# Building the position factors of an S4D kernel from TensorE turns, with cosine and sine rows stacked on the 128 partitions

## The edit

The factor in l1 now has cosine rows on partitions 0 to 63 and sine rows on 64 to 127, one tile for each half, so that a product takes all 128 partitions and there are two for each j instead of four. The rates are split into three bf16 parts and transposed; TensorE multiplies them by ramps into PSUM (`turns`, `decay_exponents`), 16 groups of 8 rows, 512 columns each. VectorE rounds the turns, TensorE subtracts the rounded ones (`reduce_turns`), and ScalarE takes one sine straight from PSUM. The decays of the first two groups come ahead of all sines, those of the other 14 groups behind them. The imaginary coefficients are moved to the upper partitions by four DMAs for each chunk. GpSimd makes two of the coefficients' three products; the lower half of the factor is VectorE's and the upper half GpSimd's. Cut to its core:

```diff
+HALF1 = L1 // 2
+NFIRST = L0 + 1
 NJ = T // 2
 CJ = 6
 CHUNKS = [(j, min(CJ, NJ - j)) for j in range(0, NJ, CJ)]
 NCH = len(CHUNKS)
+GJS = 8
+GROUPS = [(jb, h) for jb in range(NJ // GJS) for h in range(2)]
+NGR = len(GROUPS)
+EARLY = 2
+PARTS = 4
+G_BUFS = 3
+E1_BLOCKS = 6
...
+        e1 = sb("e1", [P, 2, E1_BLOCKS * GJS, L1], stack=ea)
+        trig = sb("trig", [P, 2, NJ, HALF1], stack=ea)
+        g_s = [sb(f"g_s{n}", [P, 2, CJ, L0, NC], stack=ea) for n in range(G_BUFS)]
...
+            sp.dma_start(wkv[:, :, :], w_kv.rearrange("(k p) c -> p k c", p=P)).then_inc(wkv_loaded, 16)
+            sp.dma_start(rw_early, router_t.rearrange("(k p) e -> p k e", p=P)).then_inc(router_loaded, 16)
...
+            for c in range(NCH):
+                (j0, k), u = CHUNKS[c], c % G_BUFS
+                sp.wait_ge(coef_ready, 2 * c + 2)
+                if c >= G_BUFS:
+                    sp.wait_ge(positions_summed, 2 * (c - G_BUFS + 1))
+                for h in range(2):
+                    rows = slice(h * MODES, (h + 1) * MODES)
+                    sp.dma_start(g_s[u][0:MODES, h, 0:k, :, :], g_re[c % 2][rows, 0:k, :, :]).then_inc(coef_placed[c % 2], 16)
+                    sp.dma_start(g_s[u][MODES:P, h, 0:k, :, :], g_im[c % 2][rows, 0:k, :, :]).then_inc(coef_placed[c % 2], 16)
...
-            def turn_part(n):
-                js = slice(n * PJ, (n + 1) * PJ)
-                g.tensor_tensor(cos_t[:, js, PH_FIRST:NPH], bcast(sm["u"][:, js], 2, NRUN),
-                                bcast(steps[:, PH_FIRST:NPH], 1, PJ), ALU.mult).then_inc(turns_ready, 1)
...
+            def products(c):
+                (j0, k), u = CHUNKS[c], c % 2
                 js = slice(j0, j0 + k)
-                g.tensor_tensor(dec[:, js, :], bcast(sm["ar"][:, js], 2, L1),
-                                bcast(steps[:, NPH:NPH + L1], 1, k), ALU.mult).then_inc(exponents_ready, 1)
-            def powers(c):
-                (j0, k), u = CHUNKS[c], c % E1_BUFS
-                js = slice(j0, j0 + k)
-                pool.wait_ge(trig_ready, 3 * (part_of(c) + 2))
-                pool.wait_ge(decay_ready, batch_of(c) + 2)
-                if c >= E1_BUFS:
-                    pool.wait_ge(positions_summed, 2 * (c - E1_BUFS + 1))
-                hi, lo = slice(MID, L1), slice(0, MID)
-                run = cos_t[:, js, PH_RUN:NPH]
-                g.tensor_tensor(e1_re[u][:, 0:k, hi], run[:, :, 0:MID], dec[:, js, hi], ALU.mult).then_inc(e1_ready, 1)
-                g.tensor_tensor(e1_re[u][:, 0:k, lo], run[:, :, MID:0:-1], dec[:, js, lo], ALU.mult).then_inc(e1_ready, 1)
-                run = sin_t[:, js, PH_RUN:NPH]
-                g.tensor_tensor(e1_im[u][:, 0:k, hi], run[:, :, 0:MID], dec[:, js, hi], ALU.mult).then_inc(e1_ready, 1)
-                pool.wait_ge(neg_ready, c + 1)
-                g.tensor_tensor(e1_im[u][:, 0:k, lo], sin_neg[c % 2][:, 0:k, :], dec[:, js, lo], ALU.mult).then_inc(e1_ready, 1)
...
+                if c >= 2:
+                    pool.wait_ge(coef_ready, 2 * (c - 1))
+                g.tensor_tensor(k_re[u][:, 0:k, :, :], bcast(tab_sum[:, js, :], 3, NC), bcast(c_all[:, 1, js, :], 2, L0), ALU.mult)\
+                    .then_inc(k_ready, 1)
+                g.tensor_tensor(k_im[u][:, 0:k, :, :], bcast(tab_dif[:, js, :], 3, NC), bcast(c_all[:, 0, js, :], 2, L0), ALU.mult)\
+                    .then_inc(k_ready, 1)
+
+            def powers_hi(n):
+                h, js = group_js(n)
+                pool.wait_ge(hi_decayed, n + 1)
+                pool.wait_ge(trig_ready, n + 1)
+                hi = e1[:, h, e1_js(n), HALF1:L1]
+                g.tensor_tensor(hi, trig[:, h, js, :], hi, ALU.mult).then_inc(e1_hi_ready, 1)
+
+            pool.wait_ge(tables_ready, 2)
+            products(0)
+            for c in range(NCH):
+                for n in new_groups(c):
+                    powers_hi(n)
+                if c + 1 < NCH:
+                    products(c + 1)
...
+            def decay_hi(n):
+                h, js = group_js(n)
+                act.wait_ge(exps_made, 2 * n + 1)
+                e1_free(act, n)
+                a.activation(e1[:, h, e1_js(n), HALF1:L1], grown_hi(n), ACT.Exp).then_inc(hi_decayed, 1)
+
+            def decay_lo(n):
+                act.wait_ge(exps_made, 2 * n + 2)
+                a.activation(grown_lo(n), grown_lo(n), ACT.Exp).then_inc(lo_decayed, 1)
+
+            for n in range(EARLY):
+                decay_hi(n)
+                decay_lo(n)
+
+
+            act.wait_ge(const_set, PI_SET)
+            act.wait_ge(angle_ready, 1)
...
+
+            for n in range(NGR):
+                h, js = group_js(n)
+                act.wait_ge(turns_reduced, n + 1)
+                a.activation(trig[:, h, js, :], bank[4 + n % 2][:, :].rearrange("p (j m) -> p j m", m=HALF1), ACT.Sin,
+                             scale=TURN_IN).then_inc(trig_ready, 1)
+
+            def positions(c, h):
 
                 j0, k = CHUNKS[c]
                 dst = x_t[:, :, :, :].rearrange("p l c (h j) -> p (l c) h j", h=2)
+                act.wait_ge(positions_summed, 2 * c + h + 1)
+                a.activation(dst[:, :, h, j0:j0 + k], bank[h][:, 0:k * GCOLS].rearrange("p (i x) -> p x i", i=k),
+                             ACT.Copy).then_inc(positions_kept, 1)
+
...
+
+            for c in range(NCH):
+                ahead = list(new_groups(c + 1)) if c + 1 < NCH else []
                 for h in range(2):
...
+                    for n in ahead[h * len(ahead) // 2:(h + 1) * len(ahead) // 2]:
+                        decay_hi(n)
+                        decay_lo(n)
+                    positions(c, h)
...
+            def part(n):
+                return split[:, :, :, n, :]
+
+            def by_group(t):
+                return t[:, :, :].rearrange("p a (b j) -> p a b j", j=GJS)
+
+            dve.wait_ge(const_set, SPLIT_SET)
+            ch.link(v.tensor_copy(part(0), by_group(rates)))
+            ch.link(tt(by_group(rest), by_group(rates), part(0), ALU.subtract))
+            ch.link(v.tensor_copy(part(1), by_group(rest)))
+            ch.link(tt(by_group(rest), by_group(rest), part(1), ALU.subtract))
+            v.tensor_copy(part(2), by_group(rest)).then_inc(rates_split, 1)
...
+            v.tensor_copy(rate_dec[:, :, :, :, :].rearrange("p b h a n -> p (b h) a n"),
+                          bcast(rate_turned[:, 1, :, :, :].rearrange("p b h n -> p (b h) n"), 2, 2)).then_inc(rates_kept, 1)
+            tt(rate_turn[:, :, :, :, :].rearrange("p b h a n -> p (b h) a n"),
+               bcast(rate_turned[:, 0, :, :, :].rearrange("p b h n -> p (b h) n"), 2, 2),
+               bcast(bcast(quarter[:, :], 1, 4), 3, MODES), ALU.add).then_inc(rates_kept, 1)
...
             def fraction(n):
 
-                js = slice(n * PJ, (n + 1) * PJ)
-                dve.wait_ge(turns_ready, n + 1)
-                dve.wait_ge(angle_ready, n + 1)
-                ch.link(ts(whole, cos_t[:, js, PH_FIRST:NPH], ROUND, None, ALU.add))
-                if n >= FRAC_BUFS:
-                    dve.wait_ge(trig_ready, 3 * (n - FRAC_BUFS + 2))
-                stt(frac[n % FRAC_BUFS][:, :, :], whole, ROUND, cos_t[:, js, PH_FIRST:NPH], ALU.subtract, ALU.subtract)\
-                    .then_inc(angle_ready, 1)
+                dve.wait_ge(turns_made, n + 1)
+                if n >= 2:
+                    dve.wait_ge(turns_reduced, n - 1)
+                ts(whole[n % 2][:, :, :], bank[4 + n % 2][:, :].rearrange("p (j m) -> p j m", m=HALF1), ROUND, ROUND,
+                   ALU.add, ALU.subtract).then_inc(whole_ready, 1)
...
             def coefficients(c):
 
                 (j0, k), u = CHUNKS[c], c % 2
                 js = slice(j0, j0 + k)
-                def table(t):
-                    return bcast(t[:, js, :], 3, NC)
-                def channels(t):
-                    return bcast(t, 2, L0)
-                dve.wait_ge(angle_ready, min(c + 5, PHASE_PARTS + 1))
-                ch.mark(tt(both(k), table(tab_re), channels(c_sum[:, js, :]), ALU.mult))
-                n = ch.mark(tt(k_re[:, 0:k, :, :], table(tab_sum), channels(c_all[:, 1, js, :]), ALU.mult))
-                n2 = ch.mark(tt(k_im[:, 0:k, :, :], table(tab_dif), channels(c_all[:, 0, js, :]), ALU.mult))
+                ch.link(tt(both(k), bcast(tab_re[:, js, :], 3, NC), bcast(c_sum[:, js, :], 2, L0), ALU.mult))
                 if c >= 2:
-                    dve.wait_ge(positions_summed, 2 * (c - 1))
-                ch.wait(n)
-                tt(g_re[u][:, 0:k, :, :], both(k), k_re[:, 0:k, :, :], ALU.subtract).then_inc(coef_ready, 1)
-                ch.wait(n2)
-                tt(g_im[u][:, 0:k, :, :], k_im[:, 0:k, :, :], both(k), ALU.subtract).then_inc(coef_ready, 1)
+                    dve.wait_ge(coef_placed[u], 16 * 4 * (c // 2))
+                dve.wait_ge(k_ready, 2 * c + 2)
+                tt(g_re[u][:, 0:k, :, :], both(k), k_re[u][:, 0:k, :, :], ALU.subtract).then_inc(coef_ready, 1)
```

(244 more changed lines are left out.)

216 lines of the change are left out of this document (85 added, 131 removed).

## What the kernel has to compute

```python
def _s4d_kernel(log_dt, C, B, inv_A_real, A_imag, L):      # H=128 rows, N=64 modes, L=1024
    dt = jnp.exp(log_dt)
    A = -jnp.exp(inv_A_real) + 1j * A_imag
    dtA = A * dt[:, None]
    Cc = Bc[None, :, :] * Cc
    Cc = Cc * (jnp.exp(dtA) - 1.0) / A
    ell = jnp.arange(L, dtype=jnp.float32)
    V = jnp.exp(dtA[:, :, None] * ell)
    K = 2.0 * jnp.einsum('chn,hnl->chl', Cc, V).real
...
h = _L0_tok_ref(L0_tok_log_dt, x, ...)                     # the kernel K of each of 16 batches
h = h + _L0_attn_ref(_layernorm(h, axis=-1), ...)          # causal attention, 32 heads, 8 groups
h = h + _L0_ffn_ref(_layernorm(h, axis=-1), ...)           # router over 64 experts, top 8
```

## Baseline

| what | value |
|---|---|
| median of 3 runs | 240.22 us (240.14 to 264.97) |
| profiled execution | span 238.8 us on its slowest core (232.9 to 238.8 us over the cores) |
| PE busy | 183.0 us, 77% |
| VectorE (DVE) busy | 165.1 us, 69% |
| GpSimd (POOL) busy | 117.4 us, 49% |
| ScalarE (ACT) busy | 91.0 us, 38% |

### Its profile

One profiled execution on the slowest core, in us unless ns is written; L12 is line 12 of the kernel. 1 busy time (PEld: TensorE's weight loads), 2 busy tenths in 40 slices (PEclk: granted clock), 3 DMA queues, 4 the chain that ended last, 5 costly groups with the idle time before them and its releaser, 6 DMA issues.

```text
span 238.8 us, 3476 instructions; the slowest of 8 cores (232.9 to 238.8 us)
## 1 busy us (share of the span) xinstructions
PE 183.0 (77%) x1312; PEld 157.0 (66%) x1312; DVE 165.1 (69%) x315; ACT 91.0 (38%) x155; POOL 117.4 (49%) x106
## 2 busy tenths in 40 slices
PE   0290294069899999890599999279999989999974
PEld 0290294069899999890599999158775355588740
DVE  4799999405556640699846479995865888976882
ACT  4749652874323311461034044024235253112250
POOL 3783997099997720079108348300515841920000
PEclk9999999999999999998579999858999999999985
DMA  5880000000000000018601719919019100000004
GB/s 89 213 312 7 1 3 0 1 1 3 0 0 3 0 3 0 0 38 209 196 0 32 231 74 210 220 37 261 3 25 206 32 3 0 0 3 1 0 1 176
DMA packets 8736, 15.49 MB, mean 65 GB/s; under 512 B 3024, under 2 KB 4304, under 8 KB 8720
## 3 DMA queue, kind: packets, MB, share of 16 engines
q1 hardware_dynamic: 8720, 15.27, 24.6%
HBM read 11.08 MB, written 1.05 MB: 51 GB/s over the span
## 4 chain that ended last, share of the span: by engine, by line
PE 53%; DVE 21%; POOL 12%; issue 6%; DMA 3%; ACT 3%; SPq 1%; DVEq 0%; POOLq 0%; ACTq 0%
PE bank L1084 14%; PE bank L1114 4%; POOL dec L438 4%; DMA wkv<-w_kv 3%; DVE bvr L810 3%; PE bank L1106 3%; PE bank L1261 3%; PE bank L1262 2%; PE bank L1263 2%; DVE bvr L809 2%; PE bank L1181 2%; PE bank L1138 2%; POOL e_im L453 2%; POOL e_re L451 2%; PE bank L1178 2%
## 5 line engine op out<-in xcount | busy, mean ns | idle before, releaser
L360 POOL TENSOR_TENSOR w_lo<-raw,w_hi 128x1024 fp32r<-128x1024 f32 x16 | 37.7, 2372 | 56.3 <-ACT w_hi L598 56.3
L1084 PE MATMUL bank<-g_re,e_re 64*128 64x80 f32 x256 | 41.5, 419 | 22.4 <-ACT x_t L562 11.3
L1084 PEld LDWEIGHTS bank<-g_re,e_re 64*128 64x128 f32 x256 | 35.5, 329 | 23.0 <-issue 22.1
L1084 PE MATMUL bank<-g_im,e_im 64*128 64x80 f32 x256 | 41.3, 417 | 0.0
L1084 PEld LDWEIGHTS bank<-g_im,e_im 64*128 64x128 f32 x256 | 35.7, 330 | 0.0
L790 DVE TENSOR_TENSOR g_re<-bank,k_re 128x480 f32<-128x480 f32 (+1 forms) x11 | 7.0, 638 | 25.1 <-PE bank L1084 25.1
L822 DVE BATCH_NORM_STATS2 bst<-bank 128x6 f32<-128x512 f32 x20 | 13.2, 691 | 12.9 <-PE bank L1106 11.2
L562 ACT ACTIVATE x_t<-bank 128x480 f32<-128x480 f32 (+1 forms) x22 | 11.1, 557 | 26.3 <-PE bank L1084 26.3
L1138 PE MATMUL bank<-xt_hi,w_hi 128*128 128x256 f32 x64 | 19.1, 298 | 0.0
L1139 PE MATMUL bank<-xt_lo,w_hi 128*128 128x256 f32 x64 | 18.4, 287 | 0.0
L1140 PE MATMUL bank<-xt_hi,w_lo 128*128 128x256 f32 x64 | 18.3, 287 | 0.0
(11 more groups left out here) (188 smaller groups left out, 434.8 us busy)
## 6 DMA issues: line engine op xcount, KB each, us to landing
raw<-w_q SPq DMA_DIRECT2D x8, 512.0 KB, 6.5
raw<-w_out SPq DMA_DIRECT2D x8, 512.0 KB, 4.4
q_stack<-q_hi SPq DMA_DIRECT2D x16, 128.0 KB, 3.1
q_stack<-q_lo SPq DMA_DIRECT2D x8, 128.0 KB, 2.4
out<-h SPq DMA_DIRECT2D x4, 256.0 KB, 2.1
c_all<-c_in SPq DMA_DIRECT2D x1, 640.0 KB, 7.0
wkv<-w_kv SPq DMA_DIRECT2D x1, 512.0 KB, 8.3
bo_all<-bo SPq DMA_DIRECT2D x1, 512.0 KB, 5.8
```

The lines of the kernel that those rows point to most:

```text
L360: ops.tensor_tensor(w_lo[:, n % KD, :], raw[n % SLOTS][:, :], w_hi[:, n % KD, :].bitcast(F32), ALU.subtract)\
L1084: ins = mm(bank[u * 2 + h][:, cols], e1[c % E1_BUFS][rows, i, :], gt[u][rows, i, :, :].rearrange("p l c -> p (l c)"), start=first, stop=no ...
```

## A guess before measuring

TensorE limits the position part's end; after the change, each chunk's longest loop does. Turns to 44 us, chunks 43 us and start 2 us end it near 89 instead of 95.5; with transposes, 240.2 - 6.2 = 234.0 us, range 223 to 252.

## Measured

The kernel now needs 12.9% more time.

The kernel after takes 270.72 us (270.59 to 271.13) against 240.18 us for the kernel before: a ratio of 1.129, 95% interval 1.127 to 1.131. In some executions the cores of one die show a lower granted clock and the time is some per cent longer (264.97 us once for the kernel before); the ratio leaves those out. The profiled execution took 270.76 us, with a span of 269.0 us on core 1. The forecast was 234.0 us, and its range ended at 252.

The account below looks back on a forecast made before the run.

Parts of the forecast that it names:

- Half as many records, 0.135 us each, 35 us: TensorE's position products: 256 full records on 128 partitions instead of 512 half ones, estimated 35 us instead of 55.
- Full records kept up might reach the fast pace: TensorE's position products: unbroken full records might run at 0.135 us each, not the 0.215 us of the first transposes.
- The turns end near 44 us: Stage before the position products: first sine near 15 us, then 16 groups in one chain, ending near 44 us.
- my 1.7 to 2.2: Time per group in the turns: subtract, sine, next turns, column sum, subtract, claimed as 1.7 to 2.2 us.
- A chunk costs its longest loop, 4.4 us: Position chunks after the turns: half's products, copy out and decay, GpSimd power and hand-overs, about 4.4 us each for seven.
- my 1.11: GpSimd's power within a chunk's loop, claimed to take 1.11 us.
- 240.2 - 6.2: Whole kernel: final subtraction after the position part ends near 89 us and transposes may gain 1 us, giving 234.0 us.
- The other side: Position products stay at 0.21 us a record, 6 us a chunk: part ends near 108 us, 252 us whole; slower's chance 0.33.

## Afterwards

### Why the prediction was wrong

The main cause: the stack on 128 partitions did not shorten TensorE's position products (54.6 us before, 57.0 us after), while the new stage of turns in front of them moved their start from 28.1 to 57.0 us. With the turns left out for 14 of the 16 groups, the transposes began 23.6 us earlier. The decay exponents between the products cost TensorE another 10.9 us, and its waits there fell by 11.4 us. The kernel lost 30.5 us, and the transposes behind the position part begin 30.4 us later.

1. **"Half as many records, 0.135 us each, 35 us"** failed; they took 0.223 us each, 57.0 us. This is the largest miss, 22 us. I had read four records in 0.43 us as 0.107 us for a half-array product. Each is 0.417 us long in the trace, so some four were in flight (two with the full records, 0.42 us long and 0.223 us apart), and I did not ask whether the two halves of the array shared the time. They did: with nothing but the order changed, so that neighbouring products lie on the same half, two records took the 0.43 us of four, and the kernel went from 246.9 to 284.3 us. The Trainium skill ("TensorE: Matmul & The Clock Gate") says in Part 3, on packing small matmuls, that tiles on different row groups run concurrently, and in "Why this matters for your kernels" that a product with a contraction of 32 alone takes as long as one of 128. By that rule, the trace agrees: 0.107 us a record with alternating halves, 0.213 us without, 0.223 us on all 128.

2. **"Full records kept up might reach the fast pace"** failed: 69.3 us of almost unbroken products and exponents stayed at 0.223 us a record. That the pace was TensorE's level and not a fixed price of an fp32 record is shown: with 112 columns for 80 the record fell from 0.225 to 0.12 us, and the distance between 512-column products from 0.43 to 0.21 us. Why the 80-column products stayed at the slow level is not shown. But the pace was not the whole answer. That kernel still took 266.9 us, 26 us above the kernel before.

3. **"The turns end near 44 us"** failed: TensorE was free of the turns at 55.1 us. The first sine started at 17.87 us and not at 15, behind a table load and other passes of ScalarE; that is 2.9 of the 11 us. The step from group to group is 2.45 us, above my 1.7 to 2.2, and I had then used the low end. My range did not follow from its own terms either: one pass of 0.57 us and three products of 0.25 to 0.45 us are 1.3 to 1.9 us. The chain was drawn rightly, as subtract, sine, next turns, column sum; the subtraction and its hand-over alone were 0.77 us of it, where I had 0.25 to 0.45 us. Once the rounding on VectorE also came late, behind the coefficient tables, and TensorE waited 0.56 us for it. With turns, rounding and subtraction left out for 14 of the 16 groups, the products began at 33.3 us and the transposes at 103.4 us: the turns are worth 23.6 us of the 30.4.

4. **"A chunk costs its longest loop, 4.4 us"** failed twice. TensorE works in order, so 24 records and four exponent products are 5.34 + 1.81 = 7.15 us (six of the ten steps; the others are 5.6 to 6.1 us), and that set the stage. The exponent products stood in no term of the sum, and a power on GpSimd took 1.27 us for my 1.11. And the loop beneath is longer than mine: with every second product left out the stage still took 59 us, 5.4 us a chunk, since the coefficients pass through GpSimd, VectorE and four DMAs. I had left that path out of the sum. By that kernel a faster product would have won only some 10 us.

5. **The last step, "240.2 - 6.2"**, does not follow from what stands before it: 95.5 - 89 us and 1 us more for the transposes are 7.5 us. That is 1.3 us and decides nothing.

6. **The other side, "108 us for the part, 252 us in all"**, had the right mechanism, a slow record, and the wrong size. It kept the 44 us for the turns and took 6 us a chunk; 57.0 + 69.3 us is 126 us.

What held: TensorE ends the position part in both kernels, all that follows is unchanged (142.2 and 142.0 us from the transposes to the end), and GpSimd and VectorE stayed below TensorE in the kernel as written (34.4 and 26.9 us busy in the 69.4 us of products, TensorE 68.3).

### What to carry to other kernels

Before merging small products into full-array ones, look whether the small ones alternate between row groups: compare the distance from one to the next (0.107 us here) with that of neighbours on the same group (0.213 us), by turning the order round and timing it. The length of one alone does not tell, as it was 0.42 us at this pace in all three cases: alternating, not alternating, and full. Halving the instructions saves nothing where they already ran in pairs. And a stage that must finish before the next begins is paid in full, even when it makes the later work cheaper: price its chain with one full turn of hand-overs, and put in every engine that works in program order.

### What the runs showed of the hardware

- TensorE stayed at its lower level through a stage that kept it busy. Products of 128x128 by 80 columns in fp32 ran for 69.3 us with 1.4 us of waits at 0.223 us. The 16 transposes of 128 columns behind them still took 0.215 us each; the 128-column products after those took some 0.2 us each up to 132 us and 0.11 us from there on. Products of 112 columns went over from 0.225 to 0.12 us within 6 us. The Trainium skill ("TensorE: Matmul & The Clock Gate", Part 1) says that activity releases the throttle; this trace differs for the 80-column products, and the measurement decides.
- The granted clock does not show this. (With 112 columns it did fall, to 0.50 on three cores from 101 to 110 us, while their records were at the slow pace.) The windows of the kernel after give 1.00 for the stage at the slow pace (columns: window, length, busy us and counts of PE, PEld, DVE, ACT, POOL, PEclk, DMA share, GB/s):

```profile
57.00:126.40 69.40, 68.25 (x281) 57.87 (x280) 26.86 (x43) 25.52 (x48) 34.41 (x32) 1.00 0.28 62
```

  A 512-column product follows the last by 0.43 us there, which is 1.2 columns per ns, the lower of the engine's two levels (1.2 GHz).
- At the slow pace the width of an fp32 product hardly counted between 80 and 112 columns: 0.223 us a record with 80, 0.225 us with 112 (5.39 us for 24).
- TensorE overlaps the two halves of the array even where program order only joins them: with one half at a time, four records of each half still ran together at every change of half that had no wait in it.
